# Graph mixing as 64-by-64 products on the four quarters of the TensorE array, with graphs that change places between layers

## The chip, the cores and the metric

The kernel runs on one NeuronCore of a Trainium2 chip. The metric is the device time of one launch in microseconds (us), the median of several executions. A profile is one more execution with the hardware profiler on; its span runs from the first to the last instruction.

## The reference

There are 128 graphs of 64 nodes with 256 features each. Three layers of graph attention with an MLP come first, then one more attention step, each with a residual sum and a normalisation around it. Cut to what matters here:

```python
mask = adj + eye > 0
for l in range(3):
    scores = leaky(si[:, :, None] + sj[:, None, :] + attn_b[l])      # 64 x 64 for each graph
    attn   = softmax(where(mask, scores, -inf), axis=-1)
    agg    = einsum('bij,bjd->bid', attn, x)                         # the mixing
    h      = layernorm(x + agg, g1[l], beta1[l])
    x      = layernorm(h + gelu(h @ W1[l] + b1[l]) @ W2[l] + b2[l], g2[l], beta2[l])
# then x = norm(x0 + x), one graph-attention step of another kind on x with adj, a residual sum and a norm
```

## The kernel before, in words

**Tiles.** Eight graphs make a group: `T = 4` tiles of 128 partitions, two graphs to a tile (rows 0 to 63 and 64 to 127). Sixteen groups times three layers make 48 *jobs*. `BUFS = 4` groups are in work in turn: jobs 0 to 3 are layer 0 of groups 0 to 3, jobs 4 to 7 their layer 1, jobs 8 to 11 their layer 2, then four new groups; twelve jobs are a round.

**Slots.** The program of each engine is written out by hand, slot by slot. In slot q TensorE runs the MLP of job q, and between its pieces the attention of later jobs: the mixing of job q+1 (`j.mix`), the pair scores of job q+2 (`j.score`), the per-node scores of job q+3 (`j.pair`). The last attention step, called gat, of a finished group is spread over the following slots, and its statistics and scores (`u_statistics`, `gat_scores`, sixteen times in all) fall in one slot of three. Engines run strictly in the order written and wait on counting semaphores.

**The MLP on TensorE.** `first_half(m)` is six matmuls of 512 columns into `hid`; ScalarE makes `gh` and the exact gelu, VectorE makes `gl`, the low part (`gl_part`, L956; for the next job's first piece `next_first`, L964); `second_half(m)` is twelve matmuls of 256 columns into `ff`. `first_half(m)` waits for `gl` of piece m-2, since `hid` has two buffers.

**The mixing.** `probs_turn` transposes the block-diagonal probabilities `pw` (two 64-by-64 blocks in a 128-by-128 tile) into PSUM (`turn`). `probs_out` (VectorE, L1146) adds the identity, which is the residual, and writes `pt`. `mixing` (TensorE, L825) multiplies each whole 128-by-128 `pt` tile with `xb`, 256 columns, fp32, four matmuls a job, into `big`; half of each tile is zeros. `mix_statistics` (VectorE, L926) takes means and variances of `big` tile by tile, and may begin on the first two tiles while the last two are still being multiplied. GpSimd makes the deviation, ScalarE writes the normalised rows to `xb` (`mix_norm`, L531), TensorE turns them (`z_turn`, L837), ScalarE and VectorE make `hth` and `htl` (L609, L611, L1160), and `next_half` starts the next MLP with them.

**The mask.** `new_mask` (VectorE, L1107 and L1110) adds the identity to the adjacency and turns it to 0 or a huge negative number; `pair_spread` (TensorE, L853) adds it to the scores. It is made in layer 0 alone (`j.fresh`, sixteen times) and kept in four buffers for the other two layers. Its adjacency comes by one load on SP's queue (L324; L281 the first).

In slot q VectorE's order around it is:

```python
                low_rows(1)
                split_in(*range(0, N_SPLITS - 2))
                new_mask()
                gl_part(7)
                next_pair_scores(0, 1)
                gat_leaky()
                gat_sums()
                gat_scores()
                softmax_sums(j.score)
                next_first()
```

Of the kernel before, what the change touches and what calls it, by code (L numbers as in the profile page):

```python
# [47 lines left out]
class Slot:  # L48
# [6 lines left out]
    def __init__(self, q, jobs):  # L55
# [29 lines left out]
        self.fresh = self.pair if self.pair is not None and layer_of(self.pair) == 0 else None  # L85


def graph_net_kernel(nc, x, adj, attn_w, attn_b, W1, b1, W2, b2, g1, beta1, g2, beta2, gat_W, gat_a, out):
# [10 lines left out]
    x_g = x.rearrange("(G t g) i d -> G (g i) t d", t=T, g=per_tile)  # L99
    adj_g = adj.rearrange("(G t g) i j -> G (g i) t j", t=T, g=per_tile)  # L100
# [3 lines left out]
    with ExitStack() as ctx:  # L104
# [41 lines left out]
        mask = sb("mask", [P, BUFS, T, nodes], BF16)  # L146
# [5 lines left out]
        pt = sb("pt", [P, T, P])  # L152
# [46 lines left out]
        big_t = big[:, :].rearrange("p (t d) -> p t d", t=T)  # L199
        big_k = big[:, :].rearrange("p (k n) -> p k n", k=KD)  # L200
# [48 lines left out]

        def gat_room(n):  # L250

            return wh[:, buf_of(n) % 2]
# [9 lines left out]
        def _(sp_eng):  # L262
            def load_x(g):
                sp_eng.dma_start(xb[:, g % BUFS], x_g[g]).then_inc(x_in[g % BUFS], 16)
# [16 lines left out]
            sp_eng.dma_start(adj_a[:], adj_g[0]).then_inc(S["adj_a_in"], 16)  # L281
# [34 lines left out]
            for j in slots:  # L316
# [4 lines left out]
                if j.fresh:  # L321

                    sp_eng.wait_ge(S["mask_edges"], upto_gat(j.fresh - 1 if j.fresh % ROUND else j.fresh - ROUND + 3))
                    sp_eng.dma_start(adj_a[:], adj_g[group_of(j.fresh)]).then_inc(S["adj_a_in"], 16)  # L324
# [192 lines left out]
        def _(act):  # L517
# [9 lines left out]
            def normalise(name, y, count, src=None):  # L527

                act.wait_ge(nb_ready[name], count)
                for t in range(T):  # L530
                    a = act.activation(y[:, t], (y if src is None else src)[:, t], ACT.Identity,  # L531
                                       bias=nb[name][:, t:t + 1], scale=rd[name][:, t:t + 1])
# [7 lines left out]
            for j in slots:  # L540
# [54 lines left out]
                def mix_norm():  # L595
                    if j.mix is None:
                        return
                    normalise("mix", xb[:, buf_of(j.mix)], upto(j.mix), big_t)
# [62 lines left out]
        def _(pe):  # L661
# [49 lines left out]
            for j in slots:  # L711
# [35 lines left out]
                def gat_pairs():  # L747
# [4 lines left out]
                    if j.mix is not None:  # L752
                        pe.wait_ge(S["probs_ready"], upto(j.mix))
# [11 lines left out]
                def wu():  # L765
# [6 lines left out]
                    elif j.mix is not None:  # L772
                        pe.wait_ge(S["probs_ready"], upto(j.mix))
# [13 lines left out]
                def wa_turn():  # L787
# [3 lines left out]
                    pe.wait_ge(S["probs_ready"], upto(j.mix))  # L791
# [21 lines left out]
                def mixing():  # L813
# [4 lines left out]
                    pe.wait_ge(S["probs_ready"], upto(j.mix))  # L818
# [5 lines left out]
                    for t in range(T):  # L824
                        a = pe.matmul(big_t[:, t], pt[:, t], xb[:, b, t], start=True, stop=True)  # L825
                        if t % 2:
                            a.then_inc(S["mix_done"], 1)
# [12 lines left out]
                def pair_spread():  # L840
# [10 lines left out]
                    if layer_of(j.score) == 0:  # L851
                        pe.wait_ge(S["mask_ready"], upto_gat(j.score))
                    pe.matmul(pairs.rearrange("p t n -> p (t n)"), ident_b[:], mask[:, buf_of(j.score)].rearrange(  # L853
# [35 lines left out]
        def _(dve):  # L889
# [32 lines left out]
            def statistics(name, y, count, wait_tile):  # L922

                for t in range(T):
                    wait_tile(t)
                    a = dve.bn_stats(st[name][:, t], y[:, t])  # L926
# [20 lines left out]
            for j in slots:  # L947
# [153 lines left out]
                def new_mask():  # L1101
# [3 lines left out]
                    b = buf_of(j.fresh)  # L1105
                    dve.wait_ge(S["adj_a_in"], upto_gat(j.fresh, 16))
                    dve.tensor_tensor(adj_e[:], adj_a[:], eye[:].rearrange("p (o j) -> p o j", o=1).broadcast_to(  # L1107
                        [P, T, nodes]), ALU.add).then_inc(S["mask_edges"], 1)
                    dve.wait_ge(S["mask_edges"], upto_gat(j.fresh))
                    dve.tensor_scalar(mask[:, b], adj_e[:], 0.0, OFF, ALU.is_le, ALU.mult).then_inc(  # L1110
# [31 lines left out]
                def probs_out():  # L1142
                    if j.mix is None:
                        return
                    dve.wait_ge(S["probs_turned"], upto(j.mix))
                    dve.tensor_tensor(pt[:, :, :], turn[:, :, :], ident[:].rearrange("p (o n) -> p o n", o=1).broadcast_to(  # L1146
                        [P, T, P]), ALU.add).then_inc(S["probs_ready"], 1)

                def mix_statistics():
                    if j.mix is None:  # L1150
                        return
                    statistics("mix", big_t, upto(j.mix),
                               lambda t: dve.wait_ge(S["mix_done"], upto(j.mix, 2, t // 2 + 1)))
# [76 lines left out]
```

## Time and profile before

| | before |
|---|---|
| median of 3 runs | 1466.27 us (1465.17 to 1466.33) |
| time of the profiled execution | 1465.12 us |
| its span | 1463.3 us, mean granted TensorE clock 0.987 |
| TensorE matmuls busy | 1376.4 us, 94% of the span |
| VectorE busy | 1172.3 us, 80% |
| ScalarE busy | 1035.3 us, 71% |
| GpSimd busy | 718.9 us, 49% |

The profiled execution's time is 1.8 us more than its span and 1.2 us under the median. In the profile one fp32 matmul appears as two records, each a weight load (PEld) and a matmul (PE) that stream all columns: the four matmuls of a mixing are eight records. A matmul's duration runs past the start of the next, so the time that a matmul takes from the engine is the distance between two starts.

### The profile page before, as it was taken

To read this page: it belongs to the slowest core of one execution; us is meant where nothing else is said; L and a number is where in the kernel's file an instruction comes from. 1 tells how busy PE (TensorE), PEld (TensorE's weight loads), DVE (VectorE), ACT (ScalarE), POOL (GpSimd) and SP (SyncE) were. 2 spreads that over 40 slices of the span, in tenths; PEclk is the share of its full clock that TensorE was granted. 3 is DMA by queue.
4 is the path that set the end of the run, shared out by engine and by line. 5 is a ranking of instruction groups with operands and counts; after the bars stand their busy time and mean duration, and the time that the engine had idled before them with its cause. 6 is when DMAs were issued, how large, how long until landed. Compare 5 with 4: busy or idle time off the path is not lost. (4 is left out here: it accounts for less than half of the span.)

```text
span 1463.3 us, 25226 instructions
## 1 busy us (share of the span) xinstructions
PE 1376.4 (94%) x8629; PEld 1226.9 (84%) x8629; DVE 1172.3 (80%) x3483; ACT 1035.3 (71%) x1697; POOL 718.9 (49%) x634
## 2 busy tenths in 40 slices
PE   2899999999999999999999999999999999999964
PEld 1788899998989888898888989898898988989863
DVE  5788877789797887978889697887979788796775
ACT  1667778677677777867777687767867777787644
POOL 1254453554654454455544553555555445445544
PEclk9999999999999999999999999999999999999988
DMA  7100100011000000111000000011200000020001
GB/s 248 61 30 1 34 1 1 1 36 52 15 19 1 1 19 1 51 33 48 23 16 19 1 19 2 10 43 33 69 16 15 5 1 19 1 62 1 29 9 61
DMA packets 47933, 40.57 MB, mean 28 GB/s; under 512 B 18072, under 2 KB 46012, under 8 KB 47804
## 3 DMA queue, kind: packets, MB, share of 16 engines
q1 hardware_dynamic: 47804, 38.95, 8.6%
q8 instruction: 68, 1.11, 0.3%
q14 instruction: 61, 0.50, 0.1%
HBM read 30.56 MB, written 8.39 MB: 27 GB/s over the span
## 5 line engine op out<-in xcount | busy, mean ns | idle before, releaser
L523 ACT ACTIVATE gh<-hid,cols 128x512 fp32r<-128x512 f32 x384 | 265.5, 691 | 313.3 <-PE hid L678 311.8
L686 PE MATMUL ff<-w2h,gh 128*128 128x256 f32 x1536 | 454.2, 296 | 4.3 <-DVE gl L956 4.3
L690 PE MATMUL ff<-w2h,gl 128*128 128x256 f32 x1536 | 434.8, 283 | 0.0
L688 PE MATMUL ff<-w2l,gh 128*128 128x256 f32 x1536 | 432.9, 282 | 0.0
L676 PE MATMUL hid<-hth,w1h 128*128 128x512 f32 x768 | 314.8, 410 | 23.4 <-DVE htl L1160 13.5
L956 DVE TENSOR_TENSOR gl<-hid,gh 128x512 fp32r<-128x512 f32 x336 | 229.7, 686 | 103.0 <-ACT hid L524 92.2
L686 PEld LDWEIGHTS ff<-w2h,gh 128*128 128x128 f32 x1536 | 290.4, 189 | 16.2 <-DVE gl L956 5.3
L677 PE MATMUL hid<-htl,w1h 128*128 128x512 f32 x768 | 303.2, 395 | 0.0
L678 PE MATMUL hid<-hth,w1l 128*128 128x512 f32 x768 | 303.1, 395 | 0.0
L688 PEld LDWEIGHTS ff<-w2l,gh 128*128 128x128 f32 x1536 | 290.0, 189 | 5.3
L690 PEld LDWEIGHTS ff<-w2h,gl 128*128 128x128 f32 x1536 | 289.4, 188 | 0.0
L524 ACT ACTIVATE hid<-hid,cols 128x512 f32<-128x512 f32 x384 | 252.3, 657 | 0.0
L676 PEld LDWEIGHTS hid<-hth,w1h 128*128 128x128 f32 x768 | 145.1, 189 | 59.3 <-DVE htl L1160 17.5
L416 POOL TENSOR_TENSOR rsel<-same_graph,ri 128x8 f32<-128x8 f32 x48 | 9.8, 203 | 375.1 <-DVE ri L1140 375.1
L678 PEld LDWEIGHTS hid<-hth,w1l 128*128 128x128 f32 x768 | 145.0, 189 | 33.1
L677 PEld LDWEIGHTS hid<-htl,w1h 128*128 128x128 f32 x768 | 145.3, 189 | 20.6
L446 POOL TENSOR_TENSOR xb<-xb,be_row 128x1024 f32<-128x1024 f32 x48 | 115.7, 2410 | 40.5 <-DVE xb L1012 39.9
L531 ACT ACTIVATE xb<-xb,nb_mlp,rd_mlp 128x256 f32<-128x256 f32 x192 | 99.9, 591 | 31.9 <-POOL nb_mlp L370 30.2
L474 POOL TENSOR_TENSOR xb<-xb,hb_row 128x1024 f32<-128x1024 f32 x48 | 115.7, 2410 | 3.8
L472 POOL TENSOR_TENSOR xb<-xb,g_row 128x1024 f32<-128x1024 f32 x48 | 115.5, 2407 | 0.1
L531 ACT ACTIVATE xb<-big,nb_mix,rd_mix 128x256 f32<-128x256 f32 x192 | 92.8, 573 | 15.5 <-POOL nb_mix L370 15.1
L825 PE MATMUL big<-xb,pt 128*128 128x256 f32 x384 | 92.2, 384 | 0.8 <-DVE pt L1146 0.8
(117 smaller groups left out, 2311.6 us busy)
## 6 DMA issues: line engine op xcount, KB each, us to landing
xb<-in_x_dram SPq DMA_DIRECT2D x16, 512.0 KB, 3.8
u<-in_x_dram SPq DMA_DIRECT2D x16, 512.0 KB, 4.2
out_dram<-u SPq DMA_DIRECT2D x16, 512.0 KB, 2.9
u<-in_L_gnn_W_dram SPq DMA_DIRECT2D x3, 1024.0 KB, 7.4
wh<-in_L_gnn_W_dram SPq DMA_DIRECT2D x3, 1024.0 KB, 5.8
adj_a<-in_adj_dram SPq DMA_DIRECT2D x16, 128.0 KB, 2.4
adj_t<-in_adj_dram SPq DMA_DIRECT2D x16, 128.0 KB, 2.2
g_row<-in_L_gnn_g_dram SPq DMA_DIRECT2D x2, 384.0 KB, 9.0
```

The costliest lines, as they stand in the source:

```text
L446: pool.tensor_tensor(xb[:, b], xb[:, b], row_of(be2_row, j.norm), ALU.add).then_inc(S["x_ready"], 1)
L474: pool.tensor_tensor(xb[:, b], xb[:, b], row_of(hb_row, j.mix), ALU.add).then_inc(S["h_ready"], 1)
L523: act.activation(gh[:, m % 4], hid[:, m % 2], ACT.Gelu, bias=cols[:, c:c + 1])
L524: act.activation(hid[:, m % 2], hid[:, m % 2], ACT.Gelu, bias=cols[:, c:c + 1]).then_inc(S["gelu_done"], 1)
L531: a = act.activation(y[:, t], (y if src is None else src)[:, t], ACT.Identity, bias=nb[name][:, t:t + 1], scale=rd[name][:, t:t + 1])
L676: pe.matmul(hid[:, m % 2], w1h[:, l, k, f], hth[:, b, k], start=(k == 0), stop=False)
L677: pe.matmul(hid[:, m % 2], w1h[:, l, k, f], htl[:, b, k], start=False, stop=False)
L678: a = pe.matmul(hid[:, m % 2], w1l[:, l, k, f], hth[:, b, k], start=False, stop=(k == KD - 1))
L686: pe.matmul(ff[:, t], gh[:, m % 4, n], w2h[:, l, m], start=(m == 0 and t % 2 == 0), stop=False, skip_group_check=True)
L688: pe.matmul(ff[:, t], gh[:, m % 4, n], w2l[:, l, m], start=False, stop=False, skip_group_check=True)
L690: a = pe.matmul(ff[:, t], gl[:, m % 4, n], w2h[:, l, m], start=False, stop=(m == M - 1), skip_group_check=True)
L956: dve.tensor_tensor(gl[:, m % 4], hid[:, m % 2], gh[:, m % 4].bitcast(F32), ALU.subtract).then_inc(S["gl_ready"], 1)
```

## The change

The mixing multiplies 64-by-64 blocks: for each tile t and each of its two graphs a one matmul with 64 rows and 64 weight columns, eight a job. The rows of the operands choose the upper or lower half of the array, the output partitions the left or right half. In even tiles a graph's result stays on its own rows, in odd tiles the two graphs cross over, so that all four quarters are used; the upper row half writes the first PSUM bank of `big`, the lower the second. Through the crossing, graphs change places after each layer; after three layers they are back. Six things follow from it: `pt` holds one block a graph (`probs_out` makes it in two steps of 64 partitions); the statistics and the norm read `big` through `z_of`, a list of tiles in the new order; every product raises `mix_done`, and the statistics wait for all eight; the mask has to follow the places, so it is loaded and made for each of the 48 jobs, in two buffers; each such load is four DMAs of 64 partitions; and `new_mask` waits for the pair scores of two jobs earlier.

```diff
-        self.fresh = self.pair if self.pair is not None and layer_of(self.pair) == 0 else None
+        self.fresh = self.pair
...
+    adj_n = adj.rearrange("(G c n) i j -> G n i c j", c=T // 2, n=2 * per_tile)
...
-        mask = sb("mask", [P, BUFS, T, nodes], BF16)
+        mask = sb("mask", [P, 2, T, nodes], BF16)
...
-        pt = sb("pt", [P, T, P])
+        pt = sb("pt", [P, T, nodes])
...
+        big_a = big[:, :].rearrange("p (a c d) -> p a c d", a=per_tile, c=T // 2)
+        z_of = [big_a[:, t % 2, t // 2] for t in range(T)]
...
+        def graph_at(l, t, a):
+
+            for _ in range(l):
+                t, a = a ^ t, t
+            return per_tile * t + a
...
+            def load_edges(n):
+
+                for t in range(2):
+                    for a in range(per_tile):
+                        sp_eng.dma_start(adj_a[rows_of(a), t::2], adj_n[group_of(n), graph_at(layer_of(n), t, a)]).then_inc(
+                            S["adj_a_in"], 16)
...
-            sp_eng.dma_start(adj_a[:], adj_g[0]).then_inc(S["adj_a_in"], 16)
+            load_edges(0)
...
-                    sp_eng.wait_ge(S["mask_edges"], upto_gat(j.fresh - 1 if j.fresh % ROUND else j.fresh - ROUND + 3))
-                    sp_eng.dma_start(adj_a[:], adj_g[group_of(j.fresh)]).then_inc(S["adj_a_in"], 16)
+                    sp_eng.wait_ge(S["mask_edges"], upto(j.fresh - 1))
+                    load_edges(j.fresh)
...
                     for t in range(T):
-                        a = pe.matmul(big_t[:, t], pt[:, t], xb[:, b, t], start=True, stop=True)
-                        if t % 2:
-                            a.then_inc(S["mix_done"], 1)
+                        for a in range(per_tile):
+                            i = rows_of(a)
+                            o = rows_of(a ^ (t % 2))
+                            pe.matmul(big_a[o, a, t // 2], pt[i, t], xb[i, b, t], start=True, stop=True).then_inc(
+                                S["mix_done"], 1)
...
-                    if layer_of(j.score) == 0:
-                        pe.wait_ge(S["mask_ready"], upto_gat(j.score))
-                    pe.matmul(pairs.rearrange("p t n -> p (t n)"), ident_b[:], mask[:, buf_of(j.score)].rearrange(
+                    pe.wait_ge(S["mask_ready"], upto(j.score))
+                    pe.matmul(pairs.rearrange("p t n -> p (t n)"), ident_b[:], mask[:, j.score % 2].rearrange(
...
-                    dve.wait_ge(S["mask_edges"], upto_gat(j.fresh))
+                    dve.wait_ge(S["mask_edges"], upto(j.fresh))
-                    dve.tensor_scalar(mask[:, b], adj_e[:], 0.0, OFF, ALU.is_le, ALU.mult).then_inc(
+                    if j.fresh >= 2:
+                        dve.wait_ge(S["pairs_done"], upto(j.fresh - 2))
+                    dve.tensor_scalar(mask[:, j.fresh % 2], adj_e[:], 0.0, OFF, ALU.is_le, ALU.mult).then_inc(
...
-                    dve.tensor_tensor(pt[:, :, :], turn[:, :, :], ident[:].rearrange("p (o n) -> p o n", o=1).broadcast_to(
-                        [P, T, P]), ALU.add).then_inc(S["probs_ready"], 1)
+                    for a in range(per_tile):
+                        i = rows_of(a)
+                        dve.tensor_tensor(pt[i], turn[i, :, i], eye[i].rearrange("p (o n) -> p o n", o=1).broadcast_to(
+                            [nodes, T, nodes]), ALU.add).then_inc(S["probs_ready"], 1)
...
-                    statistics("mix", big_t, upto(j.mix),
-                               lambda t: dve.wait_ge(S["mix_done"], upto(j.mix, 2, t // 2 + 1)))
+                    statistics("mix", z_of, upto(j.mix), lambda t: dve.wait_ge(
+                        S["mix_done"], upto(j.mix, T * per_tile)))
```

How it stands in the order of the engines. TensorE, slot 1, the mixing of job 2 between `first_half(3)` and `second_half(1)`, before:

```order
L676 MATMUL hid<-hth,w1h 128x512
L677 MATMUL hid<-htl,w1h 128x512
L678 MATMUL hid<-hth,w1l 128x512
L825 MATMUL big<-xb,pt 128x256 x4
L686 MATMUL ff<-w2h,gh 128x256
L688 MATMUL ff<-w2l,gh 128x256
L690 MATMUL ff<-w2h,gl 128x256
```

and in the change:

```order
L692 MATMUL hid<-hth,w1h 128x512
L693 MATMUL hid<-htl,w1h 128x512
L694 MATMUL hid<-hth,w1l 128x512
L844 MATMUL big<-xb,pt 64x256 x8
L702 MATMUL ff<-w2h,gh 128x256
L704 MATMUL ff<-w2l,gh 128x256
L706 MATMUL ff<-w2h,gl 128x256
```

The mixing keeps its place; four matmuls on 128 partitions become eight on 64.

VectorE, slot 2, from `gl_part(6)` to the node scores of job 5, whose layer is 1, before (the L917 and L919 rows split weights, in the first slots only):

```order
L956 TENSOR_TENSOR gl<-hid,gh 128x512 x2
L1160 TENSOR_TENSOR htl<-big,hth 128x512 x2
L917 CAST w1h<-u 128x2048
L919 TENSOR_TENSOR w1l<-u,w1h 128x2048
L956 TENSOR_TENSOR gl<-hid,gh 128x512
L942 ISA unread,sc<-xb,score_w,score_b 128x256
L942 ISA sc 128x1
```

and in the change:

```order
L973 TENSOR_TENSOR gl<-hid,gh 128x512 x2
L1180 TENSOR_TENSOR htl<-big,hth 128x512 x2
L934 CAST w1h<-u 128x2048
L936 TENSOR_TENSOR w1l<-u,w1h 128x2048
L1123 TENSOR_TENSOR adj_e<-adj_a,eye 128x256
L1128 TENSOR_SCALAR mask<-adj_e 128x256
L973 TENSOR_TENSOR gl<-hid,gh 128x512
L959 ISA unread,sc<-xb,score_w,score_b 128x256
L959 ISA sc 128x1
```

Two mask instructions stand ahead of `gl_part(7)` and of all that follows in the slot, in the 32 slots that had none.

SP's queue at the start of the program, up to the rows of small parameters that land in `adj_t`'s room and that TensorE's first instruction waits for, before:

```order
L277 DMA score_w<-in_L_gnn_attn_w_dram 128x512
L278 DMA score_b<-in_L_gnn_attn_b_dram 128x3
L264 DMA xb<-in_x_dram 128x4x256
L281 DMA adj_a<-in_adj_dram 128x4x64
L282 DMA adj_t<-in_L_gnn_b_dram 24x128
L286 DMA adj_t<-in_L_gnn_g_dram 6x128
L286 DMA adj_t<-in_L_gnn_beta_dram 6x128
```

and in the change:

```order
L293 DMA score_w<-in_L_gnn_attn_w_dram 128x512
L294 DMA score_b<-in_L_gnn_attn_b_dram 128x3
L280 DMA xb<-in_x_dram 128x4x256
L276 DMA adj_a<-in_adj_dram 64x2x64 x4
L298 DMA adj_t<-in_L_gnn_b_dram 24x128
L302 DMA adj_t<-in_L_gnn_g_dram 6x128
L302 DMA adj_t<-in_L_gnn_beta_dram 6x128
```

Three more DMAs stand ahead of the small parameters.

## Rows read from the trace of the kernel before

**Rows 1.** The page: span, busy time of engines, 40 slices of the span.

```profile
span 1463.3 us, 25226 instructions
PE 1376.4 (94%) x8629; PEld 1226.9 (84%) x8629; DVE 1172.3 (80%) x3483; ACT 1035.3 (71%) x1697; POOL 718.9 (49%) x634
PE   2899999999999999999999999999999999999964
PEclk9999999999999999999999999999999999999988
```

**Rows 2.** Waits of TensorE: line, whom it waited for, us in total, times, longest.

```profile
PE hid L676 <- DVE htl L1160: 13.5, 17, 2.7
PE hid L676 <- DVE gl L964: 9.7, 14, 2.1
...
PE big L837 <- ACT xb L531: 4.5, 1, 4.5
```

**Rows 3.** Timeline of TensorE (PE, PEld) around one mixing: start, duration, line.

```profile
722.30 0.19 PEld L676 LDWEIGHTS hid<-hth,w1h 128*128 128x128 f32 x1
...
723.80 1.89 PE L825 MATMUL big<-xb,pt 128*128 128x256 f32 x8
...
725.65 0.28 PE L688 MATMUL ff<-w2l,gh 128*128 128x256 f32 x1
725.77 0.28 PE L690 MATMUL ff<-w2h,gl 128*128 128x256 f32 x1
```

**Rows 4.** Groups by line and shape: count, busy us, mean ns, idle before.

```profile
L825 PE MATMUL big<-xb,pt 128*128 128x256 f32 x384 | 92.2, 384 | 0.8 <-DVE pt L1146 0.8
L926 DVE BATCH_NORM_STATS2 st_mix<-big 128x6 f32<-128x256 f32 x192 | 71.4, 419 | 16.8 <-PE big L825 13.5
L1146 DVE TENSOR_TENSOR pt<-side,ident 128x512 f32<-128x512 f32 x48 | 33.0, 687 | 29.2 <-PE side L810 29.2
L1121 DVE TENSOR_TENSOR ss<-side,sc 128x256 f32<-128x256 f32 x48 | 19.9, 414 | 0.0
L1107 DVE TENSOR_TENSOR adj_e<-adj_a,eye 128x256 bf16<-128x256 int32 x16 | 6.7, 416 | 0.0
L1110 DVE TENSOR_SCALAR mask<-adj_e 128x256 bf16<-128x256 bf16 x16 | 3.6, 227 | 0.5
```

**Rows 5.** Three slots: span, busy us of PE, PEld, DVE, ACT, POOL; clock, DMA.

```profile
694.40:722.40 28.00, 27.72 (x185) 25.05 (x185) 23.27 (x62) 20.15 (x34) 15.63 (x14) 1.00 0.11 29
722.40:750.10 27.70, 27.70 (x169) 24.80 (x168) 20.68 (x57) 19.88 (x33) 14.72 (x12) 1.00 0.07 20
750.10:778.30 28.20, 26.89 (x167) 23.48 (x166) 26.47 (x93) 23.46 (x40) 12.21 (x15) 1.00 0.03 10
```

**Rows 6.** Timeline of the third of these slots, TensorE and VectorE.

```profile
753.39 1.89 PE L825 MATMUL big<-xb,pt 128*128 128x256 f32 x8
754.46 1.62 DVE L926 BATCH_NORM_STATS2 st_mix<-big 128x6 f32<-128x256 f32 x4 [0.29 <-PE big L825]
757.06 1.40 DVE L926 BATCH_NORM_STATS2 st_out<-u 128x6 f32<-128x256 f32 x4
767.93 1.28 DVE L1160 TENSOR_TENSOR htl<-big,hth 128x512 fp32r<-128x512 f32 x2
776.35 0.69 DVE L964 TENSOR_TENSOR gl<-hid,gh 128x512 fp32r<-128x512 f32 x1
777.10 0.50 PE L676 MATMUL hid<-hth,w1h 128*128 128x512 f32 x1 [0.47 <-DVE gl L964]
```

**Rows 7.** Timeline of the start, SP's queue and TensorE.

```profile
2.12 0.51 SPq L281 DMA_DIRECT2D adj_a<-in_adj_dram  x1
2.67 0.68 SPq L282 DMA_DIRECT2D adj_t<-in_L_gnn_b_dram  x1
8.00 0.29 PE L664 MATMUL side<-ident,adj_t 36*128 36x36 f32 x1 [8.00 <-DMA adj_t<-in_L_gnn_beta_dram]
```

**Rows 8.** DMA issues: count, KB each, median us to landing.

```profile
adj_a<-in_adj_dram SPq DMA_DIRECT2D x16, 128.0 KB, 2.4
```

More of the change, by code:

```diff
@@ L530, in normalise @@
                 for t in range(T):
-                    a = act.activation(y[:, t], (y if src is None else src)[:, t], ACT.Identity,
+                    a = act.activation(y[:, t], y[:, t] if src is None else src[t], ACT.Identity,
                                        bias=nb[name][:, t:t + 1], scale=rd[name][:, t:t + 1])
@@ L597, in mix_norm @@
                         return
-                    normalise("mix", xb[:, buf_of(j.mix)], upto(j.mix), big_t)
+                    normalise("mix", xb[:, buf_of(j.mix)], upto(j.mix), z_of)
                 def turned_rows(*ks):
@@ L752, in gat_pairs @@
                     if j.mix is not None:
-                        pe.wait_ge(S["probs_ready"], upto(j.mix))
+                        pe.wait_ge(S["probs_ready"], upto(j.mix, per_tile))
                     if before.gat_wh is not None:
@@ L772, in wu @@
                     elif j.mix is not None:
-                        pe.wait_ge(S["probs_ready"], upto(j.mix))
+                        pe.wait_ge(S["probs_ready"], upto(j.mix, per_tile))
                     if j.score is not None:
@@ L790, in wa_turn @@
                     pe.wait_ge(S["wa_col_ready"], 1)
-                    pe.wait_ge(S["probs_ready"], upto(j.mix))
+                    pe.wait_ge(S["probs_ready"], upto(j.mix, per_tile))
                     for c in range(2):
@@ L817, in mixing @@
                     b = buf_of(j.mix)
-                    pe.wait_ge(S["probs_ready"], upto(j.mix))
+                    pe.wait_ge(S["probs_ready"], upto(j.mix, per_tile))
                     if j.gat_wh is not None:
@@ L925, in statistics @@
                     wait_tile(t)
-                    a = dve.bn_stats(st[name][:, t], y[:, t])
+                    a = dve.bn_stats(st[name][:, t], y[t] if type(y) is list else y[:, t])
                 a.then_inc(stats_done[name], 1)
@@ L1103, in new_mask @@
                         return
-                    b = buf_of(j.fresh)
-                    dve.wait_ge(S["adj_a_in"], upto_gat(j.fresh, 16))
+                    dve.wait_ge(S["adj_a_in"], upto(j.fresh, 16 * 2 * per_tile))
                     dve.tensor_tensor(adj_e[:], adj_a[:], eye[:].rearrange("p (o j) -> p o j", o=1).broadcast_to(
                         [P, T, nodes]), ALU.add).then_inc(S["mask_edges"], 1)
-                    dve.wait_ge(S["mask_edges"], upto_gat(j.fresh))
-                    dve.tensor_scalar(mask[:, b], adj_e[:], 0.0, OFF, ALU.is_le, ALU.mult).then_inc(
+                    dve.wait_ge(S["mask_edges"], upto(j.fresh))
+                    if j.fresh >= 2:
+                        dve.wait_ge(S["pairs_done"], upto(j.fresh - 2))
+                    dve.tensor_scalar(mask[:, j.fresh % 2], adj_e[:], 0.0, OFF, ALU.is_le, ALU.mult).then_inc(
                         S["mask_ready"], 1)
```

## The prediction

> **What bounds the kernel now.** The page comes first: TensorE is busy in 94% of the span, and in the 40 slices only the first two and the last two are below 9 tenths [rows 1]. So inside the span the end is set by TensorE's stream, and what it does not have to stream is won, unless it then waits. The waits say for what: little, but almost all of it for VectorE. The first half of an MLP waited 17 times for `htl` (13.5 us) and 14 times for the `gl` of `next_first` (9.7 us) [rows 2]. The stretches of three consecutive slots show why it is 14 of 48: in two of the three TensorE is busy to within 0.3 us and VectorE has 5 or 7 us free; in the third, which has a gat's statistics and scores, VectorE is busy 26.47 of 28.20 us and TensorE stands still 1.3 us [rows 5]. There VectorE goes almost without a pause from the mixing's statistics to `next_first` and TensorE waits for it at 777.10 [rows 6]. I call these the late slots: what VectorE gets to do more in them before `next_first` is paid in full, and in the other slots it is hidden by the 5 to 7 us.
>
> **The mixing itself.** It is eight records, and from the first start to the end of the last are 1.89 us [rows 3]. A record lasts 0.38 [rows 4], so seven distances are 1.51 us, a distance is 0.2157, and the block takes 8 x 0.2157 = 1.73 us of the engine. Times 48 that is 82.8 us. Waits ahead of it are 0.8 us in the whole run [rows 4].
>
> The change makes sixteen records out of eight, each with 256 columns as before, so one at a time they would be 3.45 us. What they cost depends on how many quarters stream at once, and the trace has no row of it: its only matmul on less than the whole array stands alone at 8.00 us [rows 7]. The bounds are all four at once, 3.45 / 4 = 0.86 us, and one after the other, 3.45 us. I take a value between them, from the order in which records stand. In every row of TensorE a record starts after the one written ahead of it, and the two passes of one fp32 matmul stand directly behind each other, 0.2157 apart [rows 3]. In the change both passes of a product use the same quarter, so the second must wait for the first; the next product, on another quarter, can start with that second pass but not ahead of it. Then every product moves the stream on by one distance instead of two, and the last one's second pass comes on top: 9 x 0.2157 = 1.94 us. Two quarters work at a time, each on a quarter of the cells, which is what one whole array did with half its block zero. That is 0.22 us a job more than before, 48 x 0.22 = +10.4 us.
>
> **The statistics** wait for all eight products instead of the first half. In the late slot they start at 754.46 after a wait of 0.29 for the mixing, and take 1.62 us because the second half is waited for once more; four such steps without a wait take 1.40 [rows 6]. They end at 756.08. With a block of 1.94 the last record starts 1.73 us after 753.39 and ends 0.38 later, at 755.50, the statistics some 0.04 us plus 1.40 later, at 756.94: 0.86 us late. Of this 0.22 is the longer block, which TensorE's own stream has too and which is counted; 0.64 us is net. Behind it in VectorE's queue stand `out_statistics`, `gl_part(3)` and the rest of the slot. In the late slots it is paid: 14 x 0.64 = +9.0 us. In the others `z_turn` could wait for the later norm, but it waited once in the whole run [rows 2], and the 5 to 7 us are there.
>
> **The masks.** 32 slots get two instructions more, 0.42 + 0.23 = 0.65 us [rows 4], 20.8 us of VectorE. They delay `gl_part(7)` and everything to `next_first`. Masks exist now in four consecutive slots of twelve, late slots are every third, so one late slot in four has its mask already: 14 x 3/4 x 0.65 = +6.8 us. If the cover of the other slots failed too it would be all 20.8. The new wait for the pair scores of two jobs earlier costs nothing, those are a whole slot old.
>
> **`pt`** in two steps of 256 elements instead of one of 512. The nearest row with 256 fp32 elements out of PSUM takes 0.414 us, the 512 take 0.687 [rows 4]; two minus one is 0.14, of which some falls to overlap. Late slots: +1 us. TensorE waited 0.8 us for `pt` in the whole run [rows 4].
>
> **The loads.** Each job's four DMAs have their wait and 0.51 us of issue each on SP's queue, ahead of the slot's other loads. They land 2.4 us after issue [rows 8], so about 4.4 us after the queue is there, while the mask is made behind `htl`, which in the slot shown ends 19 us after its start [rows 6]; hidden. At the start it is different: TensorE's first instruction, and VectorE behind it, waits until 8.00 for the parameters queued behind the first adjacency load, whose issue takes 0.51 us [rows 7]; three more are +1.5 us.
>
> **Sum.** 1465.1 (this execution) + 10.4 + 9.0 + 6.8 + 1.0 + 1.5 = 1493.8, say 1494 us. The median of the runs is 1.2 us above that execution, inside what can be told. The terms besides the block are 18.3 us, and they come whatever the quarters do; so the block must fall by 18.3 / 48 = 0.38 us, to 1.35, before anything is won.
>
> **Rivals.** *All four quarters at once*, the other side: if each quarter has a queue of its own, a pass waits only for its own quarter, the block is 0.86 us and the sum 1465.1 - 48 x 0.86 + 18.3 = 1442. For it: nothing in the data forbids it, neighbours use different quarters and banks. Against: the order argument above. It decides below 1.35 us, and is measurably faster below 1.29. The Trainium skill, TensorE: Matmul & The Clock Gate, section Part 3: Packing small matmuls, reports sixteen small pieces at once 10.6 times as fast as in turn, starts 4 ns apart; but it has matmuls starting and ending in program order, and by that rule with two passes a product the block is the forecast's. No run here shows either yet.
>
> *The switch is paid.* Going from whole array to quarters and back may need an empty array. A 256-column matmul lasts 0.28 us at a distance of 0.12, so its tail is 0.16, and a weight load that nothing covers is 0.19 [rows 3]: up to 0.35 us, twice a job, 48 x 0.70 = 33.6 us; the lower bound is nothing. I take nothing, as no row shows a gap at a change of kind (the mixing follows at the usual distance). With the forecast's block it would be 1527, with four quarters 1476. The Trainium skill, TensorEngine Tiling (Array Packing), section Key Properties, says that changing the tiling mode drains TensorE; by that rule these are the times. The rows before cannot show it, since nothing but whole-array work stands in the loop.
>
> *No overlap*: the records go one after the other. Block 3.45, 48 x 1.73 = 82.8 more than now, 1465.1 + 82.8 + 18.3 = 1566 us. For it: that is what a quarter would do if a product has to finish before another with other rows begins.
>
> **Chances.** Two passes in order without much of a switch (block 1.7 to 2.2 us): 0.43. Two in order and the switch paid: 0.15. Four at once, no switch: 0.18. Four at once with the switch, or three or so: 0.14. No overlap: 0.10. A measurement of this kernel can tell about 0.2%, 2.9 us. Faster takes the third and a little of the fourth case, 0.21; within 0.2% is a block between 1.29 and 1.41, 0.07; slower the rest, 0.72. The forecast's own range is 1484 to 1507, from its block. The whole range leaves out no overlap and the lowest blocks of four at once: 1446 to 1535.
>
> **What would show it.** Starts of the sixteen records: pairs that coincide and a distance of 0.2157 for the forecast, four together for the first rival, a gap ahead of the first and behind the last for the second. TensorE's wait for `next_first` should grow from 9.7 us to some 26, its wait for `htl` little; `next_first`'s late slots should be about 1.3 us longer beside the block's own change, the others only by the block. The first TensorE instruction should start near 9.5 us. What would make it wrong is the block: each 0.1 us is 4.8 us of the time. A smaller error would be VectorE having pauses in the late slots that take up the delay (then the 16 us of masks and statistics shrink), or `htl` becoming late in the others.

## The result, and the profile after

| | before | after |
|---|---|---|
| median of 7 runs each | 1465.4 us (1463.88 to 1466.53) | 1460.86 us (1460.37 to 1463.17) |
| span of the profiled execution | 1463.3 us | 1459.1 us |
| start of the first and of the last mixing | 26.67, 1360.05 us | 26.96, 1354.32 us |

The ratio is 0.9973, 95% interval 0.9964 to 0.9982: 0.27% faster, 4.5 us, a little more than what can be told from no change. The forecast was 1494 us. The four quarters do work at once, and a price is paid at each change of kind: the fourth of the five cases in the chances, with a smaller price than was worked out there.

The page of after, the lines that answer to [rows 1]:

```profile
span 1459.1 us, 26328 instructions
PE 1361.5 (93%) x9013; PEld 1177.6 (81%) x9013; DVE 1203.2 (82%) x3595; ACT 1034.6 (71%) x1697; POOL 722.1 (49%) x634
PE   2899999999999999999999999999999999999965
```

**The block.** TensorE's timeline of after around one mixing (start, duration, line), against [rows 3]:

```profile
719.20 0.39 PE L693 MATMUL hid<-htl,w1h 128*128 128x512 f32 x1
719.43 0.39 PE L694 MATMUL hid<-hth,w1l 128*128 128x512 f32 x1
719.75 1.09 PE L844 MATMUL big<-xb,pt 64*64 64x256 f32 x16
720.77 0.39 PE L702 MATMUL ff<-w2h,gh 128*128 128x256 f32 x1
721.00 0.27 PE L704 MATMUL ff<-w2l,gh 128*128 128x256 f32 x1
```

Sixteen records last 1.09 us where eight lasted 1.89. Their starts one by one, in us from the first (the order of the products in the program is A to H, each of two passes, A and E, B and F and so on on one quarter; which records belong together is read from their groups of four):

```
A1 B1 C1 D1   0      0.007  0.014  0.020
A2 B2 C2 D2   0.267  0.274  0.280  0.287
E1 F1 G1 H1   0.483  0.489  0.496  0.503
E2 F2 G2 H2   0.699  0.705  0.712  0.719
then L702 at 1.024, L704 at 1.249
```

Four records start together, the next four 0.267 later, then one distance of 0.216 each: but for 0.05 at the first step, sixteen records in four distances, 0.86 us, as the first rival had it. But the stream loses time at both ends. The mixing starts 0.32 us behind L694 where 0.23 is the distance of two such matmuls (719.20 to 719.43): 0.09 lost. Four distances end at 0.86, L702 could start there and L704 0.12 behind it, at 0.98; L704 comes at 1.25: 0.27 lost, with the 0.05 of the first step in it. From outside the sum is the same: L694 to L704 takes 721.00 - 719.43 = 1.57 us. Before, L688 started 1.85 us behind the first mixing record [rows 3], with the usual 0.23 ahead of that 2.08. So the block gives back 0.51 us a job: from 1.73 to 1.22, and 1.22 - 0.86 = 0.36 us is what the change of kind and back costs. All but the first of the 48 mixings show these distances to 0.02 us, before and after.

The weight loads of after at the same place (PEld) show where the overlap is lost:

```profile
719.20 0.19 PEld L694 LDWEIGHTS hid<-hth,w1l 128*128 128x128 f32 x1
719.75 0.15 PEld L844 LDWEIGHTS big<-xb,pt 64*64 64x64 f32 x4 [0.36 <-issue]
```

Before, the first load of the mixing started at 723.58, 0.22 us ahead of its product. Here it starts with its product, 0.36 us behind the end of the last whole-array load, and the load of L702 starts with L702 as well. At either change of kind the next weights are not loaded while the products of the other kind still stream.

**The late slots.** The distances between the starts of five mixings in a row, before and after, in us:

```
before   29.13   29.59   28.45   28.58
after    29.36   29.35   29.09   28.07
change   +0.23   -0.24   +0.64   -0.51
```

In 19 of the 47 distances the change is -0.51 or -0.50, the block alone. A late slot, the third here, is 0.64 longer, so it loses 1.15 us beside the block. VectorE's and TensorE's timeline of this slot in after, against [rows 6]:

```profile
749.10 1.09 PE L844 MATMUL big<-xb,pt 64*64 64x256 f32 x16
...
750.34 1.43 DVE L943 BATCH_NORM_STATS2 st_mix<-big 128x6 f32<-128x256 f32 x4
752.43 1.40 DVE L943 BATCH_NORM_STATS2 st_out<-u 128x6 f32<-128x256 f32 x4
763.59 1.28 DVE L1180 TENSOR_TENSOR htl<-big,hth 128x512 fp32r<-128x512 f32 x2
764.79 0.41 DVE L1123 TENSOR_TENSOR adj_e<-adj_a,eye 128x256 bf16<-128x256 int32 x1
765.24 0.23 DVE L1128 TENSOR_SCALAR mask<-adj_e 128x256 bf16<-128x256 bf16 x1
772.60 0.69 DVE L981 TENSOR_TENSOR gl<-hid,gh 128x512 fp32r<-128x512 f32 x1
...
773.34 0.50 PE L692 MATMUL hid<-hth,w1h 128*128 128x512 f32 x1 [1.05 <-DVE gl L981]
```

Counted from the start of the mixing, the statistics end at 2.67 us here and at 2.69 before, although they wait for everything; `htl` starts at 14.49 (before 14.54) and `next_first` at 23.50 (before 22.96). From there TensorE has 0.60 us less to do (L704 comes at 1.25 and not at 1.85; the 0.09 stand ahead of the mixing). VectorE gains only 0.02 of it up to the end of the statistics and 0.05 up to `htl`, and from `htl` to `next_first` it takes 0.59 longer, with the mask between them. That is 0.55 + 0.59 = 1.14 of the 1.15. The row of the windows for this stretch, against the third of [rows 5] (span, then PE, PEld, DVE, ACT, POOL busy):

```profile
745.81:774.65 28.84, 26.56 (x176) 22.39 (x175) 27.35 (x96) 23.38 (x39) 12.05 (x14) 1.00 0.06 20
```

VectorE has 0.9 us more to do than in [rows 5], and the stretch is 0.64 longer.

The groups of after that answer to [rows 4], and TensorE's waits that answer to [rows 2]:

```profile
L844 PE MATMUL big<-xb,pt 64*64 64x256 f32 x768 | 53.4, 394 | 1.0 <-DVE pt L1166 1.0
L943 DVE BATCH_NORM_STATS2 st_mix<-big 128x6 f32<-128x256 f32 x192 | 68.1, 417 | 8.5 <-PE big L844 5.0
L1166 DVE TENSOR_TENSOR pt<-side,eye 64x256 f32<-64x256 f32 x96 | 40.4, 421 | 28.8 <-PE side L826 27.2
L1123 DVE TENSOR_TENSOR adj_e<-adj_a,eye 128x256 bf16<-128x256 int32 x48 | 19.9, 414 | 0.0
L1128 DVE TENSOR_SCALAR mask<-adj_e 128x256 bf16<-128x256 bf16 x48 | 10.9, 227 | 1.6
```

```profile
PE hid L692 <- DVE htl L1180: 15.5, 17, 3.3
PE hid L692 <- DVE gl L981: 14.4, 13, 1.8
...
PE ff L702 <- DVE gl L973: 6.8, 5, 1.6
PE hid L692 <- DVE gl L973: 1.7, 6, 0.6
```

**The start**, against [rows 7]:

```profile
2.12 2.65 SPq L276 DMA_DIRECT2D adj_a<-in_adj_dram  x4
4.82 0.61 SPq L298 DMA_DIRECT2D adj_t<-in_L_gnn_b_dram  x1
5.47 0.28 SPq L302 DMA_DIRECT2D adj_t<-in_L_gnn_g_dram  x1
5.79 0.29 SPq L302 DMA_DIRECT2D adj_t<-in_L_gnn_beta_dram  x1
...
8.11 0.29 PE L680 MATMUL side<-ident,adj_t 36*128 36x36 f32 x1 [8.11 <-DMA adj_t<-in_L_gnn_beta_dram]
```

The four issues take 2.65 us instead of 0.51, so the last parameters are issued at 5.79 and not at 3.71, 2.1 us later, and yet TensorE starts 0.11 us later. Issue was not what they waited for: they landed about 2 us after their issue ended here, about 4 before.

**The whole.** First mixing +0.3; 47 distances at -0.51 would be -24.0, they sum to -6.0, so 18.0 us are lost beside the block; behind the start of the last mixing +1.5. Together -4.2, the change of the span.

One of the 47 holds something else. The distance that starts at 663.30 in before is 31.37 us long and 29.53 in after; the like one, twelve jobs later, has 29.50 and 29.55. In before TensorE waits 2.1 us for `next_first` in it, and from 688 to 692 us its granted clock is 0.57, mostly the lower level of 1.2 GHz; in after the granted clock of this distance is 1.00. Two kernels made from the changed one (below, quarter by quarter and the mask ahead of the sums) have the lower clock there too, 0.95 on average over the distance, so these 1.9 us are not put down to the change. Without them 19.9 us are lost beside the block: 12.7 in the twelve late distances, 3.9 in ten distances next to late ones and 3.3 in the first five. Behind the last mixing the mean granted clock is 0.88 before and 0.85 after, which goes the other way; how much of the +1.5 it makes is not shown.

### The profile page after: what moved, and what is told of

The parts are those of the page before. It is cut to its first block and busy times, and to the rows that moved or that the text cites. A ratio compares the mean times of both kernels' runs of the same rounds, so it can differ in the third digit from the quotient of the medians.

```text
span 1459.1 us, 26328 instructions
## 1 busy us (share of the span) xinstructions
PE 1361.5 (93%) x9013; PEld 1177.6 (81%) x9013; DVE 1203.2 (82%) x3595; ACT 1034.6 (71%) x1697; POOL 722.1 (49%) x634
## 5 line engine op out<-in xcount | busy, mean ns | idle before, releaser
L702 PE MATMUL ff<-w2h,gh 128*128 128x256 f32 x1536 | 450.1, 293 | 6.8 <-DVE gl L973 6.8
L704 PE MATMUL ff<-w2l,gh 128*128 128x256 f32 x1536 | 432.1, 281 | 0.0
L702 PEld LDWEIGHTS ff<-w2h,gh 128*128 128x128 f32 x1536 | 289.9, 189 | 35.6 <-issue 18.1
L694 PE MATMUL hid<-hth,w1l 128*128 128x512 f32 x768 | 303.0, 395 | 0.0
L704 PEld LDWEIGHTS ff<-w2l,gh 128*128 128x128 f32 x1536 | 289.8, 189 | 4.1
L694 PEld LDWEIGHTS hid<-hth,w1l 128*128 128x128 f32 x768 | 144.9, 189 | 33.2
L384 POOL TENSOR_TENSOR rd_mix<-ve_mix,half 128x4 f32<-128x4 f32 x48 | 49.1, 1024 | 70.6 <-DVE ve_mix L951 70.6
```

The source lines that it names most:

```text
L694: a = pe.matmul(hid[:, m % 2], w1l[:, l, k, f], hth[:, b, k], start=False, stop=(k == KD - 1))
L702: pe.matmul(ff[:, t], gh[:, m % 4, n], w2h[:, l, m], start=(m == 0 and t % 2 == 0), stop=False, skip_group_check=True)
L704: pe.matmul(ff[:, t], gh[:, m % 4, n], w2l[:, l, m], start=False, stop=False, skip_group_check=True)
```

## The experiments

All ratios are to the kernel before, run beside it on the same chip, with their 95% interval. My theory after the result: each quarter works through its own queue, a pass waits for its own quarter alone (the block without its ends is 0.86 us), and 0.36 us a job are the change from the whole array to quarters and back. Rivals: program order binds and something else makes the block short; the 0.36 us are the eight semaphore increments of the block, and not the change of kind.

### Two quarters alone, in the kernel before

The mixing as eight products a job with a quarter each, but no graph changes place, so only the two quarters on the diagonal work. Statistics wait for all products and `pt` is made in two steps, as in the change; masks as before.

```diff
-                    for t in range(T):
-                        a = pe.matmul(big_t[:, t], pt[:, t], xb[:, b, t], start=True, stop=True)
-                        if t % 2:
-                            a.then_inc(S["mix_done"], 1)
+                    for s in range(T):
+                        for a in range(per_tile):
+                            i = rows_of(a)
+                            t = (s + 2 * a) % T
+                            pe.matmul(big_t[i, t], pt[i, t], xb[i, b, t], start=True, stop=True).then_inc(
+                                S["mix_done"], 1)
```

> The kernel before, with each graph's 64-by-64 product on the quarter of its own rows and columns, so that two quarters work and no graph changes place; masks as before. Theory of own queues (a pass waits only for its own quarter): the first passes of the two quarters start within some 10 ns, sixteen passes on two quarters take 8 x 0.2157 = 1.73 us, the switch seen in the changed kernel (0.09 us ahead, 0.27 behind) makes the block 2.09; +17.3 us, statistics that wait for all +9.0, pt in two steps +1: 1.018 of before. Theory of program order (the record's): the second quarter starts 0.22 us after the first, block 2.30 with the switch, +38 us: 1.026. If one product ended before the next begins: block 3.8, +110 us: 1.075.

Measured: 1492.25 us, 1.0186 (1.017 to 1.0201). TensorE's timeline around one mixing of it:

```profile
737.04 0.39 PE L678 MATMUL hid<-hth,w1l 128*128 128x512 f32 x1
737.36 1.94 PE L828 MATMUL big<-xb,pt 64*64 64x256 f32 x16
739.23 0.38 PE L686 MATMUL ff<-w2h,gh 128*128 128x256 f32 x1
739.46 0.28 PE L688 MATMUL ff<-w2l,gh 128*128 128x256 f32 x1
```

Two records start together (0 and 0.007, then 0.267 and 0.273, 0.482 and 0.489), sixteen in eight distances of 0.216, and L678 to L688 takes 2.42 us, 0.34 more than before. That is 1.73 of streaming and the 0.36 of the ends, to 0.02. The ordinary slots grew by 0.35. Half as many quarters, twice the streaming, the same ends: own queues, and the ends don't depend on how many quarters work.

### The statistics' wait alone, in the kernel before

```diff
-                               lambda t: dve.wait_ge(S["mix_done"], upto(j.mix, 2, t // 2 + 1)))
+                               lambda t: dve.wait_ge(S["mix_done"], upto(j.mix, 2)))
```

> The kernel before, with the statistics of the mixing waiting for its last matmul and not for its second; nothing else. Late-slot theory: 14 slots by 0.64 us, +9.0 us, ratio 1.006, all of it in every third slot. Rival, VectorE's pauses in those slots take it up: 1.000. Rival, every slot pays: +31 us, 1.021.

Measured: 1477.19 us, 1.0085 (1.0071 to 1.0098), 11.8 us between the medians. Late slots are 0.65 us longer, as expected; most others 0.00; but ten of those next to a late slot 0.33 to 0.65. The cover of the others is not whole, which I had taken it to be.

### The mask for each job alone, in the kernel before

The adjacency still comes by one load of 128 KB a job.

```diff
-        self.fresh = self.pair if self.pair is not None and layer_of(self.pair) == 0 else None
+        self.fresh = self.pair
...
+                    if j.fresh >= 2:
+                        dve.wait_ge(S["pairs_done"], upto(j.fresh - 2))
```

> The kernel before, with the mask loaded and made for each of the 48 jobs (one load each, as before), nothing else. Late-slot theory: 0.65 us in 14 x 3/4 late slots, +6.8 us, ratio 1.005, every third slot longer and the others as before. Rival, hidden: 1.000. Rival, all 32 new masks are paid: +20.8 us, 1.014.

Measured: 1472.32 us, 1.0053 (1.004 to 1.0065), 6.9 us between the medians. The nine late slots that get a new mask grew by 0.31 to 0.98 us, most of them by about 0.6. But three slots of the first round, where no slot is late yet, grew by 0.58 to 0.61 too; why they pay is open. Most others grew by 0.00.

### Both products of a quarter behind each other, in the changed kernel

```diff
-                    for t in range(T):
-                        for a in range(per_tile):
-                            i = rows_of(a)
+                    for t, a in ((0, 0), (2, 0), (0, 1), (2, 1), (1, 0), (3, 0), (1, 1), (3, 1)):
+                        i = rows_of(a)
```

> The changed kernel with its eight products in another order: both of one quarter, then both of the next. Theory of own queues, deep: TensorE hands records to quarters however far ahead they stand, so the block stays 1.22 us and the ratio to before 0.997. Theory of own queues, shallow: a quarter holds one running pass and one with its weights loaded, and what stands behind a third one waits, whatever its quarter; then each next quarter starts some 0.45 us after the one before, the block is about 2.6 us with the switch, +65 us on the changed kernel, ratio 1.04.

Measured: 1463.52 us, 0.9987 (0.9977 to 0.9997). The first passes of the four quarters start at 0, 0.013, 0.026 and 0.040 us, though three more records of the quarter ahead stand between two of them, and the block is 0.02 us longer. Twelve records are written ahead of the last quarter's first pass, nine of which start after it, so the order of the products hardly matters for the block. The late slots are 0.16 us longer than in after, which the block does not explain; that is open.

The Trainium skill, TensorE: Matmul & The Clock Gate, section Part 3: Packing small matmuls, has matmuls start and end strictly in program order, with weight loads alone pulled ahead. Here a quarter's second product, written directly behind its first, starts at 0.48, behind the first passes of three products that are written after it. The measurement decides: across quarters the order does not bind.

### A split block, in the changed kernel

The mixing in two halves with three whole-array matmuls of `second_half(1)` between them, so that the change of kind comes twice a job and back; no work is added.

```diff
-                mixing()
-                second_half(1)
+                mixing((0, 1))
+                if j.mlp is not None:
+                    pe.wait_ge(S["gl_ready"], upto(j.mlp, M, 2))
+                    mlp2_part(j.mlp, 1, (0,))
+                mixing((2, 3))
+                if j.mlp is not None:
+                    mlp2_part(j.mlp, 1, (1, 2, 3)).then_inc(S["mlp2_done"], 1)
```

> The changed kernel with the mixing cut in two halves of four products and three whole-array matmuls of the MLP between them: the array is switched four times a job, not twice. If the gaps ahead of and behind the block (0.09 and 0.27 us) are the price of the switch: +0.36 us a job, 17 us, and 5 us more in the late slots since the statistics wait for the later half; +22 us on the changed kernel, ratio to before about 1.012. If they belong to the end of a mixing and not to the switch: 5 us alone, ratio 1.001.

Measured: 1485.56 us, 1.0141 (1.0126 to 1.0157), 24.7 us above after. TensorE's timeline:

```profile
730.80 0.39 PE L694 MATMUL hid<-hth,w1l 128*128 128x512 f32 x1
731.12 0.66 PE L844 MATMUL big<-xb,pt 64*64 64x256 f32 x8
731.71 0.39 PE L702 MATMUL ff<-w2h,gh 128*128 128x256 f32 x1
731.93 0.28 PE L704 MATMUL ff<-w2l,gh 128*128 128x256 f32 x1
732.05 0.28 PE L706 MATMUL ff<-w2h,gl 128*128 128x256 f32 x1
732.26 0.66 PE L844 MATMUL big<-xb,pt 64*64 64x256 f32 x8
732.85 0.39 PE L702 MATMUL ff<-w2h,gh 128*128 128x256 f32 x1
```

The same loss stands on both sides of each half: 0.32 and 0.21 us ahead (0.23 and 0.12 are usual), and again 0.22 from L702 to L704 behind. An ordinary slot is 0.37 longer than in after. From L694 to the first L704 and from there to the second L704, each half costs 0.35 us beside its two distances and the usual ones of the matmuls around it: a second pair of changes costs what the first costs.

### Half of the semaphore increments, in the changed kernel

Only the last product of each quarter raises the semaphore, and the statistics wait for these four.

```diff
-                            pe.matmul(big_a[o, a, t // 2], pt[i, t], xb[i, b, t], start=True, stop=True).then_inc(
-                                S["mix_done"], 1)
+                            m = pe.matmul(big_a[o, a, t // 2], pt[i, t], xb[i, b, t], start=True, stop=True)
+                            if t >= 2:
+                                m.then_inc(S["mix_done"], 1)
```

> The changed kernel with the semaphore raised by the last product of each quarter alone, four times a job and not eight. If the 0.27 us behind the block are semaphore updates, they shrink by about half: 48 x 0.13 = 6 us, ratio to before 0.993. If they are the switch back to the whole array: no change, 0.997.

Measured: 1462.02 us, 0.9973 (0.9963 to 0.9983), the same as after. L694 to L704 takes 1.57 us, to the hundredth what it takes in after. The 0.36 us are not the increments. With the split block this leaves the change of kind. The Trainium skill, TensorEngine Tiling (Array Packing), section Key Properties, says that a change of the tiling mode drains TensorE; the traces agree with it as far as they go: the first weight load behind each change starts only with its own product, and both ways together cost 0.36 us.

### The mask at the end of the slot, in the changed kernel

It was to take the mask's 0.65 us off the path in the late slots.

```diff
-                new_mask()
                 gl_part(7)
...
                 next_first()
+                new_mask()
```

> The changed kernel with new_mask behind next_first, at the end of VectorE's slot. Late-slot theory: the masks no longer delay next_first, where TensorE waits; 6.8 us less than the changed kernel, and up to 9 with the four late slots that had theirs before: ratio to before 0.991 to 0.993. Rival: the delay moves to mlp_sum of the next slot, which frees ff for TensorE, and nothing is won: 0.997.

Measured: 1532.2 us, 1.046 (1.0445 to 1.0474), and both theories fell. Its groups for the mask, and VectorE's and GpSimd's timelines at the end of a late slot:

```profile
L1128 DVE TENSOR_SCALAR mask<-adj_e 128x256 bf16<-128x256 bf16 x48 | 81.0, 1688 | 1.7
L1123 DVE TENSOR_TENSOR adj_e<-adj_a,eye 128x256 bf16<-128x256 int32 x48 | 59.6, 1241 | 0.0
```

```profile
722.66 1.16 DVE L1123 TENSOR_TENSOR adj_e<-adj_a,eye 128x256 bf16<-128x256 int32 x1
723.85 2.27 DVE L1128 TENSOR_SCALAR mask<-adj_e 128x256 bf16<-128x256 bf16 x1
726.05 1.27 DVE L1014 TENSOR_TENSOR xb<-ff,xb 128x512 f32<-128x512 f32 x2
...
722.49 1.04 POOL L438 TENSOR_TENSOR pw<-ex,rsel 128x512 f32<-128x512 f32 x1
723.49 2.55 POOL L488 TENSOR_TENSOR xb<-xb,g_row 128x1024 f32<-128x1024 f32 x1
```

The two instructions, 0.41 and 0.23 us where they stood, take 1.24 and 1.69 on average. GpSimd's `pw` runs to 723.53 and `adj_e` ends at 723.82; GpSimd's next one runs from 723.49 to 726.04 and the mask, begun at 723.85, ends at 726.12. They seem to be held up until GpSimd is through. That is 48 x 2.29 = 110 us more for VectorE, and 71 us of it were paid on the path (1532.2 against 1460.9): TensorE now waits for `mlp_sum` (L1014), which stands next in VectorE's queue, 55.4 us in 33 waits, where after has none. So the rival was right that the delay moves there, but not that it costs nothing. New theory: what cost the time is GpSimd's instruction that was running, not the late place. The next two runs test it.

### The mask ahead of the softmax sums, and the mask on GpSimd

The first of the two, in the changed kernel, moves the mask only to a late place at which GpSimd waits for VectorE's sums:

```diff
-                new_mask()
                 gl_part(7)
...
                 gat_scores()
+                new_mask()
                 softmax_sums(j.score)
```

> The changed kernel with the mask made at the end of the slot, but ahead of the softmax sums and not behind the first gl of the next job. With the mask behind next_first both of its VectorE instructions took longer (1241 ns in place of 414, 1688 in place of 227), and ended as a GpSimd instruction of 1 to 2.5 us ended that had begun ahead of them. Theory A (a running GpSimd instruction holds these two up): ahead of the sums GpSimd waits for the sums and is idle, so the mask takes its 0.64 us again, and the time is that of after within 5 us, 1459 to 1466, ratio 0.997 to 1.000. Theory B (it is the late place itself, that the next slot's sums come later): 1500 us or more, ratio above 1.02.

Measured: 1465.99 us, 1.0007 (0.9997 to 1.0016). The mask's two instructions there (shortest, median, longest in ns):

```profile
L1128 DVE TENSOR_SCALAR mask<-adj_e x48: 226/227/520, 13.1 to 1321.8; 128x256 bf16<-128x256 bf16 x48
...
L1123 DVE TENSOR_TENSOR adj_e<-adj_a,eye x48: 393/417/425, 12.6 to 1321.3; 128x256 bf16<-128x256 int32 x48
```

They are back at 417 and 227 ns, and the late slots at +0.66, as in after. Most of the 5.1 us above after fall in two distances: the first, for which no cause is shown, and the one with the lower clock in the middle. So this late place is harmless, and a running GpSimd instruction is what held the two up. A place behind `next_first` without a busy GpSimd was not run. The Trainium skill, SBUF — State Buffer, section Who interferes with whom, says the same as a rule: a VectorE instruction with two inputs in SBUF, or one in a two-port mode, and a GpSimd instruction that reads SBUF shut each other out for a whole instruction; the 227 ns that became 2277 (the median) agree.

The second takes the mask off VectorE. GpSimd makes it in three instructions (copy, add, compare) behind the `u` deviation, where it is idle in the late slots; VectorE's two go.

```diff
...
+                    if j.fresh >= 1:
+                        pool.wait_ge(S["mask_ready"], upto(j.fresh - 1))
+                    pool.tensor_copy(adj_e[:], adj_a[:]).then_inc(S["mask_edges"], 1)
...
                 u_deviation()
+                new_mask()
                 gat_probabilities(j.gat_soft)
```

> The changed kernel with the mask of each job made on GpSimd, behind the u deviation and ahead of the GAT probabilities, in three instructions (copy to bf16, add of the identity, comparison); the result is the same. In the late slots of after VectorE is busy almost without a gap, and GpSimd stands idle from 764.2 until the softmax sums of the slot near 772.5, over 8 us. Theory A (late slots are bound by VectorE's work): 0.65 us go out of 14 late slots, 9 us, and a part out of the slot ahead of them: 1449 to 1453 us, ratio to before 0.990. Theory B (VectorE's work is not what the late slots are bound by, or the GpSimd instructions hold VectorE up as in the run with the mask at the slot's end): 1460 us or more, ratio 0.997 or more.

Measured: 1455.42 us, 0.9934 (0.9919 to 0.9949): faster than both kernels, by 9.8 us than before and 5.4 than after. GpSimd's timeline in a late slot, and TensorE's wait at its end:

```profile
761.03 0.40 POOL L431 CAST adj_e<-adj_a 128x256 bf16<-128x256 int32 x1
761.51 0.68 POOL L433 TENSOR_TENSOR adj_e<-adj_e,eye 128x256 bf16<-128x256 bf16 x1
762.27 1.17 POOL L438 TENSOR_SCALAR mask<-adj_e 128x256 bf16<-128x256 bf16 x1
768.94 0.20 POOL L449 TENSOR_TENSOR rsel<-same_graph,ri 128x8 f32<-128x8 f32 x1 [5.50 <-DVE ri L1163]
...
769.52 0.50 PE L710 MATMUL hid<-hth,w1h 128*128 128x512 f32 x1 [0.58 <-DVE gl L999]
```

The mask takes 2.4 us in GpSimd's pause, and TensorE's wait for `next_first` falls from 1.05 to 0.58. The expected 9 us came to 5.4, between the ranges of the two theories: in most late slots 0.43 us came back, not 0.65, and nine of the other distances lost 0.06 to 0.11. Why not all of it came is open.

The slots of all nine side by side, as the change of the distance between mixings against the kernel before (medians; the third column is the late slots):

| | ordinary | late |
|---|---|---|
| after | -0.51 | +0.64 |
| two quarters | +0.35 | +0.83 |
| statistics' wait | 0.00 | +0.65 |
| mask for each job | 0.00 | +0.60 |
| quarter by quarter | -0.49 | +0.80 |
| split block | -0.14 | +1.37 |
| four increments | -0.51 | +0.67 |
| mask at the end | -0.48 or +0.75 | +4.35 |
| mask ahead of the sums | -0.51 | +0.66 |
| mask on GpSimd | -0.51 to -0.42 | +0.21 |

The table leaves out the first slots and ten next to late ones, which lie between the columns: in after -0.24 to +0.23, with the statistics' wait alone 0.33 to 0.65.

## Why the prediction was wrong

**The step that failed** is the order argument in the part on the mixing: "the next product, on another quarter, can start with that second pass but not ahead of it", hence two quarters at a time and 1.94 us. It carried over from whole-array rows, in which each record needs the same cells as the one ahead and could not have started earlier in any case; such rows cannot tell an order that binds from cells that are taken. The starts of after, the two quarters and the quarters one by one show that a pass waits for its own quarter alone. The streaming is 0.86 us, as the first rival said.

**The switch** was taken as nothing because "no row shows a gap at a change of kind", while the kernel before has no such change in its loop: that absence was no evidence. Its bound was 0.70 us a job, and it costs 0.36. With it the block is 1.22 us and not 1.94, below the 1.35 at which the prediction put the point of no gain. The prediction's own sum with this one term changed is 1465.1 - 48 x 0.51 + 18.3 = 1459 us; measured 1460.9. The price given to the case, 1476, was high by 48 x 0.34 = 16 us of switch.

**The terms beside the block** were 18.3 us, and the trace has 20.3: the span's -4.2 and 48 x 0.51 = 24.5 for the block; without the lower clock of before it is some 22. That the sum comes so near is in part luck, since its parts are less right:
- *Statistics.* 0.64 us net a late slot was forecast for a block of 1.94; the waiting alone, with the block of before, measured 0.65 in the late slots. With the block of after it is 0.58 at the end of the statistics. But slots next to the late ones pay too, so the wait alone made 11.8 us and not 9.0: "in the others ... the 5 to 7 us are there" was too wide.
- *Masks.* 6.8 forecast, 6.9 measured alone, but not in the late slots only: three slots of the first round paid 0.6 us each, which the prediction took as covered. In the late slot shown the mask costs 0.59 us and not 0.65.
- *`pt`.* Two steps take 0.84 us instead of 0.69 a job, as forecast; 0.55 + 0.59 leaves 0.01 of the late slots' 1.15 for it.
- *Start.* +1.5 forecast, +0.1 measured: the landing, not the issue, sets when the parameters are there.
- *Where it shows.* The late slots were to be 1.3 us longer beside the block, and are 1.15. But TensorE's wait for `next_first` grew to 14.4 us, not 26. The waits for `htl` and `next_first` grew by 6.7 us against [rows 2], those for `gl_part` by 4.2 (4.3 before, 8.5 after), some 11 us in all; the rest of what was lost in the distances is not found in the waits.

**What bounds the kernel** was read rightly for the ordinary and the late slots: what TensorE does not stream is won to the hundredth in ordinary slots (-0.51), and what VectorE gets in a late slot ahead of `next_first` is paid there. It was read too kindly for the slots next to the late ones and for the first ones, which had been taken as covered.

## What to carry to other kernels

Before you take a rule of order from rows, ask whether those rows could have shown anything else: records that share all cells are in order whatever the queue does. Count a change of array shape as a cost of its own, by the pair (0.36 us here, so two blocks of quarters cost twice), and pack small products into one block. And before an instruction is moved to a free place on its engine, look at what the engine that it may collide with is doing there: two VectorE instructions of 0.64 us cost 2.9 beside a busy GpSimd, and nothing extra beside an idle one.

## What was not expected of the hardware

- Four 64-by-64 fp32 products stream at once, each pass 0.22 to 0.27 us behind the one ahead of it on its own quarter, with starts 0.007 us apart across quarters; one quarter's second product does not hold up another quarter's first that is written behind it.
- A change from whole-array matmuls to quarters and back costs 0.36 us together with four quarters at work and 0.34 with two, and the first weight load behind each change starts with its own product and not ahead of it.
- GpSimd makes the mask of 128 by 256 in 0.40 + 0.68 + 1.17 us in the slot shown; VectorE in 0.41 + 0.23 when GpSimd is idle, and up to 2.3 us for the last one when it is not.
- Three more DMA issues ahead of the parameters moved TensorE's first instruction, which waits for their landing, by 0.1 us, though the issue came 2.1 us later.
